# A convolution's D term by a GpSimd product and identity matmuls, instead of on the Toeplitz diagonals

**Profile.** The page is one execution under the profiler, slowest core; times in us unless marked ns, Lnnn a source line. Parts: engine busy times, 40 slices in busy tenths (PEclk is TensorE's granted clock), DMA queues, the critical chain, the costliest instruction groups (busy, mean ns, idle before and its releaser), DMA issues.

```text
span 295.0 us, 5573 instructions; the slowest of 8 cores (286.8 to 295.0 us)
## 1 busy us (share of the span) xinstructions
PE 244.8 (83%) x2196; PEld 152.7 (52%) x2196; DVE 185.4 (63%) x433; ACT 138.4 (47%) x239; POOL 73.0 (25%) x110
## 2 busy tenths in 40 slices
PE   6544766947998879969989989897999997999990
PEld 6424534734555423323333423264878885888880
DVE  1669969943469676945887899965348962031126
ACT  4201264495550646527989578746563111121121
POOL 8900091032000061101111112200561341053221
PEclk9965597798997979977999999999999999999996
DMA  6332007017232155554417427800000000000002
GB/s 150 104 78 72 4 9 40 0 25 192 99 87 84 57 174 113 127 169 142 146 32 247 153 85 272 286 3 4 2 4 0 2 0 6 0 2 0 0 0 71
DMA packets 13606, 22.44 MB, mean 76 GB/s; under 512 B 3463, under 2 KB 9767, under 8 KB 13575
## 3 DMA queue, kind: packets, MB, share of 16 engines
q10 hardware_dynamic: 4672, 11.78, 12.6%
q1 hardware_dynamic: 7815, 10.01, 12.6%
q0 software_dynamic: 1088, 0.22, 1.7%
HBM read 18.94 MB, written 3.13 MB: 75 GB/s over the span
## 4 chain that ended last, share of the span: by engine, by line
PE 63%; DVE 14%; ACT 9%; issue 8%; DMA 5%; ACTq 1%; DVEq 0%
PE psum L1665 20%; PE psum L1281 7%; PE psum L1298 7%; PE psum L1240 6%; PE psum L1720 5%; ACT probabilities L1111 3%; PE psum L851 3%; PE psum L575 3%; PE psum L807 3%; DMA d_fa_reward_by_group<-in_conv_rows 3%; PE psum L1756 2%; DMA q_rows<-minus_max_rows 2%; PE psum L819 2%; DVE ln_stats L479 1%; PE psum L586 1%
## 5 line engine op out<-in xcount | busy, mean ns | idle before, releaser
L1111 ACT ACTIVATE probabilities<-psum 128x1024 f32<-128x1024 f32 (+3 forms) x72 | 51.0, 741 | 27.4 <-PE psum L1281 26.3
L1161 DVE CUSTOM_DVE_ANT_0 x<-psum,causal_mask 128x410 bf16<-128x410 f32 x64 | 39.7, 634 | 16.4 <-PE psum L1240 16.3
L1164 DVE TENSOR_REDUCE max_partial<-psum 128x1 f32<-128x512 f32 (+1 forms) x48 | 29.7, 618 | 9.1 <-PE psum L1240 8.7
L1240 PE MATMUL psum<-k_rows_early,q_rows 100*128 100x154 bf16 (+2 forms) x128 | 31.6, 303 | 3.5 <-DVE max_partial L1161 2.0
L1050 POOL TENSOR_SCALAR_AFFINE_SELECT probabilities<-probabilities 128x256 f32<-128x256 f32 x32 | 13.9, 435 | 70.8 <-ACT probabilities L1111 70.7
L123 POOL TENSOR_TENSOR gated_low<-gated_raw,gated_high 128x512 fp32r<-128x512 f32 x14 | 18.1, 1290 | 45.8 <-DVE gated_high L1622 25.2
L1298 PE MATMUL psum<-probabilities,v_rows 128*32 128x512 f32 (+3 forms) x288 | 28.5, 469 | 0.2
L1281 PE MATMUL psum<-q_rows,k_rows_early 103*128 103x512 bf16 (+1 forms) x80 | 24.9, 397 | 3.8 <-DMA q_rows<-minus_max_rows 2.4
L1665 PE MATMUL psum<-gelu_low,h_T_rounded 128*128 128x512 f32 x64 | 25.0, 391 | 1.7 <-ACT gelu_raw L1513 1.7
L1665 PE MATMUL psum<-gated_low,h_T_rounded 128*128 128x512 f32 x64 | 25.1, 393 | 0.1
L1665 PE MATMUL psum<-gelu_high,h_T_rounded 128*128 128x512 f32 x64 | 25.0, 390 | 0.0
(11 more groups left out here) (236 smaller groups left out, 506.5 us busy)
## 6 DMA issues: line engine op xcount, KB each, us to landing
h_T_raw<-in_h_T ACTq DMA_DIRECT2D x16, 512.0 KB, 4.3
w_T_raw<-in_w_T ACTq DMA_DIRECT2D x6, 512.0 KB, 5.5
k_scratch<-parts SPq DMA_DIRECT2D x4, 384.0 KB, 3.8
x<-in_x SPq DMA_DIRECT2D x1, 1024.0 KB, 7.9
q_scratch<-parts SPq DMA_DIRECT2D x2, 384.0 KB, 7.6
k_rows_early<-k_scratch SPq DMA_DIRECT2D x3, 252.0 KB
q_rows<-q_scratch SPq DMA_DIRECT2D x3, 192.0 KB
k_rows_late<-k_scratch SPq DMA_DIRECT2D x3, 192.0 KB
```

What stands on the lines that cost most here:

```text
L1111: act.activation(PR[:, gs % RPS, pr, :, off:512], m.ps[:, b0:b0 + 2, off:512], ACT.Exp).then_inc(e_dn, 1)
L1161: v.tensor_tensor_reduce(masked[k % 2][:, 0:width], bank, m.mask[:, mask:mask + width], 1.0, LOWEST, ALU.add, ALU.max, mxp[:, h, tiles, c] ...
L1164: v.tensor_reduce(mxp[:, h, tiles, c], bank.rearrange("p (a b) -> p a b", a=number), AX_X, ALU.max).then_inc(red, 1)
L1240: mm = nc.tensor.matmul(m.ps[:, bank, col:col + kn], Q[0:MASKED, HG * n + h, P * i:P * i + P], keys(m, MASKED, HG * n + h, k0, kn), start= ...
```

**Old kernel.**

- median of 3 runs: 298.27 us (297.57 to 299.09)
- the profiled execution's own time: 296.7 us
- its span, slowest core (core 5): 295.0 us (cores 286.8 to 295.0)
- TensorE / VectorE / ScalarE / GpSimd busy: 83% / 63% / 47% / 25%
- granted TensorE clock in slices of 7.4 us, tenths: 9 9 6 5 5 9 from the start

**Reference program.**

```python
powers = exp(k_idx[:, None] * (delta[0] * A)[None, :])
K = einsum('ln,dn->ld', powers, C)
y = convolve(u, K)[:, :L]            # by fft in the reference
y = y + u * D
y = ifft(fft(y) * freq_align + reward)
y = (y - mean) / sqrt(var + LN_EPS) * gamma + beta
x = layernorm(x + y)                 # then attention, layernorm, feed-forward
```

**Patch.** The Toeplitz product is copied plainly, two banks by VectorE and two by ScalarE. GpSimd multiplies x by D and freq_align (both loaded to all partitions), and four full-width identity matmuls put that into the output banks, half way through the small matmuls; the carried matmuls of two of the four chunks in a tile are issued at 3/4 and 7/8 of the small ones. On ScalarE the rounding of the weights now stands before the copy of the small products. Some semaphores of the feed-forward are shared, with the same order of waits.

```diff
+    def toeplitz_copy(copy, eng, n):
+        per, bank = C // BANKS, TZ_BANKS[n]
+        eng.wait_ge(tz_mm, min(n, 2) + 1)
+        copy(TZ[:, :, per * bank:per * bank + per], m.ps[:, bank, :].rearrange("p (l d) -> p d l", l=per)).then_inc(tz_cp, 1)
...
     def gpsimd(gp):
...
+        gp.wait_ge(df_ld, 16)
+        gp.tensor_tensor(dfr[:, 0, :], dfr[:, 0, :], dfr[:, 1, :], ALU.mult).then_inc(xd, 1)
+        gp.wait_ge(xd, 1)
+        gp.wait_ge(x_ld, 16)
+        gp.tensor_tensor(XD[:, :, :], X[:, :, :], dfr[:, 0, :].unsqueeze(1).to_broadcast([P, NT, D]), ALU.mult).then_inc(xd, 1)
         gp.wait_ge(w_ld, 64)
...
     def scalar(act):
         for g in range(QT):
-            act.dma_start(dg[C * g:C * g + C, :, :],
-                          a["conv_rows"][:, CD * g:CD * g + CD].partition_broadcast(C)).then_inc(dg_ld, 16)
+            act.dma_start(dg[C * g:C * g + C, :],
+                          a["conv_rows"][REWARD, CD * g:CD * g + CD].partition_broadcast(C)).then_inc(dg_ld, 16)
+        act.dma_start(dfr[:, :, :], a["conv_rows"][D_ROW:FA_ROW + 1].partition_broadcast(P)).then_inc(df_ld, 16)
...
+        for n in (1, 3):
+            toeplitz_copy(act.copy, act, n)
         for r in range(QT):
             act.wait_ge(xc_mm, r + 1)
...
-        act.wait_ge(s1_mm, 1)
-        to, of = by_chunk(slice(0, 2))
-        act.activation(to, of, ACT.Copy).then_inc(s1_cp, 1)
         act.wait_ge(w_ld, 64)
         for n, (high, low, raw) in enumerate((m.w, m.c)):
             if n:
                 act.wait_ge(pool, 18)
             act.activation(high[:, :, :], raw[:, :, :], ACT.Copy).then_inc(w_hi, 1)
+        act.wait_ge(s1_mm, 1)
+        to, of = by_chunk(slice(0, 2))
+        act.activation(to, of, ACT.Copy).then_inc(s1_cp, 1)
...
     def vector(v):
...
-        v.wait_ge(pool, 4)
-        v.tensor_reduce(same[:, :], m.ident[:, :].rearrange("p (g l) -> p l g", g=QT), AX_X, ALU.add).then_inc(v_dn, 1)
+        for n in (0, 2):
+            toeplitz_copy(v.tensor_copy, v, n)
         v.wait_ge(dg_ld, 16 * QT)
-        v.tensor_tensor(dfa[:, :], dg[:, D_ROW, :], dg[:, FA_ROW, :], ALU.mult).then_inc(v_dn, 1)
         for o, col in ((0, FIRST), (1, SECOND)):
-            v.tensor_scalar(reward2[:, :, o], dg[:, REWARD, :], column(col), None, ALU.mult).then_inc(rw, 1)
-        v.wait_ge(v_dn, 5)
-        v.tensor_tensor(DD[:, :, :], same[:, :].unsqueeze(1).to_broadcast([P, CD, C]),
-                        dfa[:, :].unsqueeze(2).to_broadcast([P, CD, C]), ALU.mult).then_inc(v_dn, 1)
-        v.wait_ge(v_dn, 6)
-        per = C // BANKS
-        for n, bank in enumerate(TZ_BANKS):
-            v.wait_ge(tz_mm, min(n, 2) + 1)
-            ls = slice(per * bank, per * bank + per)
-            v.tensor_tensor(TZ[:, :, ls], m.ps[:, bank, :].rearrange("p (l d) -> p d l", l=per), DD[:, :, ls],
-                            ALU.add).then_inc(tz_cp, 1)
+            v.tensor_scalar(reward2[:, :, o], dg[:, :], column(col), None, ALU.mult).then_inc(rw, 1)
...
     def tensor(pe):
...
+        def carried_in(r):
+            pe.wait_ge(cs_rd, 2 + r)
+            for g in (0, 2, 1, 3):
+                half = slice(NS * (g // 2), NS * (g // 2) + NS)
+                mm = nc.tensor.matmul(m.ps[C * r:C * r + C, Y_BANK + g, :], carried[half, :],
+                                      SR[half, r, g % 2].rearrange("p d t -> p (d t)"),
+                                      start=False, stop=False, skip_group_check=True, tile_position=(NS * (g // 2), C * r))
+            return mm
+
         pe.wait_ge(part_rd, 2)
         for i in range(CD):
+            if i == CD // 2:
+                pe.wait_ge(part_rd, 4)
+                pe.wait_ge(xd, 2)
+                for g in range(QT):
+                    nc.tensor.matmul(m.ps[:, Y_BANK + g, :], m.ident[:, :],
+                                     XD[:, :, CD * g:CD * g + CD].rearrange("p t d -> p d t"),
+                                     start=True, stop=False, skip_group_check=True)
+            if i == 3 * CD // 4:
+                pe.wait_ge(a_dn, 10)
+                carried_in(0)
+            if i == 7 * CD // 8:
+                carried_in(1)
             for g in range(QT):
...
-        pe.wait_ge(cs_rd, 2)
-        pe.wait_ge(part_rd, 4)
-        pe.wait_ge(a_dn, 10)
-        for r in range(QT):
-            pe.wait_ge(cs_rd, 2 + r)
...
+        for r in range(2, QT):
+            mm = carried_in(r)
```

**Estimate beforehand.** The first 42 us, the convolution, were taken as bound by one chain with no engine full. Terms -3.0 + 5.0 - 1.5 - 1.5 - 0.3 + 0.5 gave -0.8 us, or -2.5; middle -1.3: 297.0 us, range 294.8 to 299.2.

**After the run.** New time over old: 1.0079, so slower.

The changed kernel took 300.55 us (median of 11 runs, 297.86 to 302.7) against 298.06 us for the kernel before on the same chip; the ratio is 1.0079, with a 95% interval from 1.0044 to 1.0114. It is slower. The profiled execution took 300.71 us, its slowest core spans 299.0 us (the cores 292.5 to 299.0), where the profiled execution of before spanned 286.8 to 295.0 us.

The account below looks back on a forecast made before the run.

Parts of the forecast that it names:

- The part sums begin 2.6 us earlier, 3.0 us with the clock: TensorE's part sums, freed from VectorE's Toeplitz sums, start about 2.6 us earlier; the full clock may add 0.4 us.
- VectorE's chain of states moves up by the same 3 us: In the convolution, VectorE's chain of states was to start 3 us earlier, along with the part sums.
- The identity passes cost 5 us, half of them at the full clock's 0.43 us: Eight added TensorE passes of 512 columns, 0.43 or 0.85 us each by clock, 3.4 to 6.8 us; counted as 5 us.
- Pauses give back 1.5 us, perhaps more: Identity passes fall about where TensorE pauses 1.53 us for instructions, which arrive meanwhile: 1.5 us back, perhaps more.
- Half of the carried matmuls in a pause gives back 1.5 us: Half of TensorE's carried 4.23 us moves into the later pause among the small matmuls, returning some 1.5 us.
- The sum of x and beta may hold the copies for 0.5 us: VectorE's 2.28 us sum, now close behind the copy of the small products, may delay the output copies 0.5 us.
- GpSimd's product is done by 21 us: GpSimd's new product of x and D should end by 21 us, before it is needed.
- The layer norm passes the difference on nearly whole: The layer norm behind the convolution is a chain, so it passes the convolution's change in time on nearly whole.
- The strongest way to the other side: Identity passes wholly at half clock, small passes pausing as before: 6.8 us for 3 saved, ending at 299.8 us.

**Why the prediction was wrong.**

The main cause of the loss is that the earlier start of the part sums, for which the change was made, did not come, and that TensorE was given more work than its pauses gave back. The forecast had the convolution end 0.8 to 1.3 us earlier; VectorE's output copies began 4.1 us later (43.4 us for 39.2; all such times are medians of the eight cores of one profiled execution). Some 1.2 us of it is a later start of the small matmuls (20.6 us for 19.4). The rest is the stretch from them to the reward matmul, 20.9 us in place of 17.8. With the weights rounded where they were before, the stretch was 20.8 us; with the carried matmuls last again as well, 19.5 us, so their spreading cost 1.3 us (the load of the D rows was moved in the same step, but where another kernel's small matmuls began 2.3 us earlier, the stretch changed by 0.2 us only). Without the identity matmuls on top of that it was 18.1 us, so these cost 1.4 us. Some 0.3 us is left open.

- **The part sums begin 2.6 us earlier, 3.0 us with the clock.** This step failed, and it is the largest miss: the part sums began 1.4 us and the small matmuls 1.2 us later. The wait for VectorE's Toeplitz sums did go, from 1.9 us in the median to nothing on all cores. But TensorE's Toeplitz product in front of it began at 8.6 us in place of 5.9 and ended at 15.0 us in place of 11.4. The prediction had put what could delay it at nothing. The first cause is shown: the new load's issue on ScalarE's queue moved VectorE's product z_row into GpSimd's fill of v_rows, and it took 1.35 to 2.84 us in place of 0.25 to 0.35 us on six of eight cores. With the fill made to wait, the small matmuls began at 18.3 us, 1.1 us ahead of before. The second is shown too: GpSimd's product of x and D held VectorE's two reward products, which stand ahead of the part sums times c (up to 2.98 us for the two in the changed kernel; 4.74 us with the load moved, where they met in full). The third is seen but its reason is open: with the load moved and both meetings out of the way, the Toeplitz product began at 5.9 us as before but ended at 12.9 us, behind a pause in the arrival of its instructions of 2.6 us in place of 1.05, and the small matmuls began at 19.4 us, no earlier than before. So the gain that could be had was 1.1 us at best. The 2.6 us itself was read from the slowest core; over the eight the wait was 0.4 to 3.1 us.
- **VectorE's chain of states moves up by the same 3 us.** Failed: it ended at 38.5 us in place of 33.1, as GpSimd's split of the weights now ran beside it. With the weights rounded later it ended at 34.6 us, and the output copies at 43.2 us in place of 43.4, so in the changed kernel this cost nothing.
- **The identity passes cost 5 us, half of them at the full clock's 0.43 us.** Mis-sized: 7.27 us on all cores. The clock did rise among them, but they kept 0.87 us each, because they read elements 256 apart. With the operand contiguous they took 0.85 us each at the half clock and 0.43 us at the full, 5.7 us for the eight in the median.
- **Pauses give back 1.5 us, perhaps more.** Right in kind, too low: the pauses between the bursts of small matmuls fell from 6.4 to 2.1 us in the median.
- **Half of the carried matmuls in a pause gives back 1.5 us.** Wrong in its sign. Behind the identity passes no pause was left to fill; with all carried matmuls last, none came back. Eight passes alone took 1.91 us; two groups side by side took 1.93 us for sixteen. Spread, the 32 took 5.75 us; together they took 3.03 us where the clock stayed full, and 4.15 us in the median before.
- **The sum of x and beta may hold the copies for 0.5 us.** It did not: it ended at 43.75 us and the copies began at 43.82 on core 1, 1.57 us behind the reward matmuls, as before.
- **GpSimd's product is done by 21 us.** It was, at 17.9 us, but the question should have been whom it blocks while it runs.
- **The layer norm passes the difference on nearly whole.** Borne out in direction: the convolution ended 4.1 us later and the ratio was 1.0079, some 2.4 us. On another chip the mean core span of the changed kernel was 2.7 us over before, and on a third that of the same kernel with the weights rounded later 5.2 us. Why the share differs is open.

The strongest way to the other side was said to end at 299.8 us, 0.75 us short of the measured time, but that figure does not follow from its own terms: 6.8 us for 3.0 saved, on 298.3, is 302.1 us, and 300.8 us with the other terms of the sum (1.5 and 0.3 us off, 0.5 us on). Of its two conditions one was near in size for another reason (7.27 us through the reading order, not the clock), and the other, pauses as before, did not hold. That it came close is luck.

The meeting of VectorE and GpSimd agrees with the Trainium skill, SBUF — State Buffer, section "Who interferes with whom": the pair of ports that the two share is held for a whole instruction, and the one that comes second is fully blocked. By the same section of the Trainium skill a tensor_scalar can enter a two-port mode, in which it needs the pair; z_row at 0.25 us when it began 0.12 us ahead of the fill and 2.74 us beside it agrees, though on core 5 it began 0.10 us ahead by the trace and still took 2.84 us. That section of the Trainium skill also says that a VectorE instruction with two inputs in SBUF contends with a GpSimd instruction that reads SBUF; VectorE's step of the states beside the split, 4.35 us in place of 1.28, agrees. No run here shows the port itself.

The pace of the identity passes agrees with the Trainium skill, SBUF — State Buffer, section "Door 1: The DMA port swizzle", whose note on lines of 16 bytes says that each access which crosses to a new line pays. Elements 256 apart cross one each time; 0.87 us against 0.43 us at the full clock fits, though no run tried a stride in between.

**What to carry to other kernels.**

A wait is to be read on all cores before its saving is put into a sum, and so is what stands in front of it: here the slowest core showed 2.6 us, the median was 1.9 us, and the saving that could be had was 1.1 us at best, because the work ahead of the wait ended later too. When work is moved to GpSimd, or a start is shifted by a few tenths, look for every VectorE instruction that now runs beside a long GpSimd one: here products of 64 columns, 0.25 us each alone, took up to 2.84 us beside a fill of 2.02 us and up to 4.58 us beside a product of 4.52 us. Matmuls put into a pause pay only as far as the pause still exists: the spread carried matmuls cost 1.3 us. Their price includes the order in which they read their operand.

**What the runs showed of the hardware.**

- An issue of 0.68 us on ScalarE's queue, or 0.12 us between two cores in the same execution, decided whether a VectorE product of 0.25 us took 2.74 us beside a GpSimd fill of 2.02 us.
- A full-width fp32 pass of 512 columns took 0.87 us at both clocks when its elements lay 256 apart; with neighbouring elements it took 0.85 us at the half clock and 0.43 us at the full.
- Removing 7.27 us of matmuls from TensorE left the stretch as long as it was (21.0 for 20.9 us), because pauses, a wait for VectorE and the half clock took its place.
- GpSimd's product wrote 8 tiles interleaved (an element every 8) as fast as in rows, 4.6 us for 4.5.
- Four kernels that began TensorE's Toeplitz product at 5.9 us, as before, had its 205th pass 1.1 to 1.9 us later (11.5 to 12.4 us for 10.5); a 16 KB transfer on the instruction queue began 2.3 to 2.5 us ahead of it each time.
